# Sinkhorn potentials in PSUM banks of their own, with front, back and score banks packed

## The chip, the cores and the metric

The kernel runs on one core of a Trainium2 chip. Its engines are TensorE (PE, with its weight loads as PEld), VectorE (DVE), ScalarE (ACT), GpSimd (POOL) and SyncE (SP, which here only issues DMAs). They run their own instruction streams side by side and wait for one another by semaphores. SBUF is the working memory of 128 partitions; PSUM is the memory that PE writes its products to, eight banks of 512 fp32 values per partition. The metric is the device time of one execution in microseconds; lower is better.

## The reference

A LoRA pair per batch row, a sigmoid attention over it, a second LoRA pair, and a feed-forward part that mixes four streams with a matrix from 50 Sinkhorn steps. x is 128 x 64 x 1024, rank 16, four heads (and four streams) of 256.

```python
def _L0_cond_ref(x, A, B, adapter_ids):          # cond2 is the same with 64 adapters
    Bx = jnp.einsum('bni,bri->bnr', x, B[adapter_ids])
    return jnp.einsum('bnr,bor->bno', Bx, A[adapter_ids])
def _L0_attn_ref(x, bv_q, bv_k, bv_v):
    xh = x.reshape(B, T, H, HD)
    Q = xh * _ste_sign(bv_q); K = xh * _ste_sign(bv_k); V = xh * _ste_sign(bv_v)
    scores = jnp.einsum('bthd,bshd->bhts', Q, K) * scale
    attn = jnp.where(causal, jax.nn.sigmoid(scores * 4.0), 0.0)
    return jnp.einsum('bhts,bshd->bthd', attn, V).reshape(B, T, D)
def sinkhorn_log(logits, num_iters=50, tau=0.1):
    Z = logits / tau
    def step(carry, _):
        u, v = carry
        u = -jax.nn.logsumexp(Z + v[..., None, :], axis=-1)
        v = -jax.nn.logsumexp(Z + u[..., :, None], axis=-2)
        return ((u, v), None)
    (u, v), _ = jax.lax.scan(step, (u0, v0), None, length=num_iters)
    return jnp.exp(Z + u[..., :, None] + v[..., None, :])
def _L0_ffn_ref(x, ...):
    x_norm = x * jax.lax.rsqrt(jnp.mean(x * x, axis=-1, keepdims=True) + RMS_EPS)
    H_res = sinkhorn_log((x_norm @ W_res.T).reshape(B, T, n, n) + H_res_base)
    H_pre = jax.nn.softmax(x_norm @ W_pre.T + H_pre_base, axis=-1)
    H_post = jax.nn.softmax(x_norm @ W_post.T + H_post_base, axis=-1)
    H_res = (1.0 - g) * I + g * H_res
    y = jnp.einsum('btnc,btn->btc', x_streams, H_pre) @ W_branch
    x_mixed = jnp.einsum('btij,btjc->btic', H_res, x_streams)
    return (x_mixed + jnp.einsum('btc,btn->btnc', y, H_post)).reshape(B, T, nC)
x = x + _L0_attn_ref(_L0_cond_ref(x, ...), ...)
x = x + _L0_ffn_ref(_L0_cond2_ref(x, ...), ...)
```

## The kernel before

**Two loops of 16.** The 128 rows of the batch are 64 pairs in 16 groups of four pairs. The first loop (iterations b = 0 to 15) works in the rank-16 space: for group b + 1 the front (`xb`, `split`, `turn`, `query`, `score`), for group b the attention and what follows it (`magnitude`, `power`, `logarithm`, `minus`, `weight`, `mask`, `attend`, `cross`, `turn2`, `logit`). Early iterations also build tables, and `branch` adds one or two products of the second adapter table with W_branch in iterations 4 to 7 (one each) and 8 to 13 (two each). The second loop (slots 16 to 31, group g in slot 16 + g) loads x again, expands each pair by `spread_u2`, `turn_u` and `final`, and adds the sum to x (`add`, L1175), eight additions of 128 x 512 per slot, before the result is stored.

**Four Sinkhorn chains beside them.** Chain c holds the 4 x 4 matrices of 16 pairs (groups 4c to 4c + 3). A chain has 106 ticks (NTICK), and `rounds` places 9.64 of them in each slot from slot 4c + 4 on: chain 0 in slots 4 to 14, chain 1 in 8 to 18, chain 2 in 12 to 22, chain 3 in 16 to 26. An iteration of the first loop has 12 points at which the ticks that are due are set in, a slot of the second has 8. The ticks of several chains that are due together form a round. An ordinary tick is half a Sinkhorn step in four instructions: VectorE weighs the matrix with the last potential (`k_weigh`, L1016, 128 x 256: `kr` or `kc` times `uv`, repeated over rows or columns), VectorE sums (`k_add`, L1023, to 128 x 64), ScalarE takes the logarithm (`k_log`, L721) and then exp of its negative, the next potential (`k_recip`, L725, into `uv`). All these tiles are parts of the SBUF tensor `zone`. In a round VectorE does all weighings and then all sums; ScalarE all logarithms and then all exponentials.

**Order.** Each engine's order is written out in the program; nothing reorders it. An engine that waits holds up all that is behind it. The order of PE in an iteration is front of the next group, `branch`, `turn`, `query`, `attend`, `score` of the next group, `cross`, second `branch`, `turn2`, `logit`. ScalarE copies the branch product out of PSUM (L667) in its own fixed place, after `keep_o` for the second one. GpSimd masks half of the attention (L1229, SBUF to SBUF), fetches table rows and spreads them (L1198, L1209, L1220); in the second loop it makes `obd` (L1275) and `ubuf` (L1288) from SBUF operands.

**PSUM.** `ps` is all eight banks. Front products of even groups are in bank 0, of odd ones in bank 1; `attend` to `logit` use bank 2 or 3 in the same way, and `branch` takes the one of these that the current group doesn't use. The four score products of a group fill half of banks 4, 5, 6 and 7 each. In the second loop banks 0 and 1 take the turned `ubuf` and banks 4 to 7 the sums.

## Time and profile before

| | |
|---|---|
| median of 3 runs (lowest to highest) | 781.88 us (781.67 to 783.19) |
| the profiled execution: its time, its span | 781.15 us, 779.4 us |
| busy PE / PEld | 524.9 / 364.0 us |
| busy DVE / ACT / POOL | 518.1 / 315.9 / 205.3 us |
| granted TensorE clock, mean | 0.762 of full speed |
| moved by DMA | 166.19 MB, 213 GB/s |

Busy times are unions, so instructions that overlap in an engine's pipeline count once, while a mean is that of single instructions from start to end. "idle before" is time in which the engine did nothing ahead of an instruction, with what ended it. Matmuls of fp32 show as two instructions each.

### The profile page before, as it was taken

The page shows a single profiled execution, that of the slowest core. Times are in us where ns is not written, and L with a number is a line of the kernel's source. Part 1 is how long each engine was busy: PE and PEld are TensorE (multiplying, and loading weights), DVE is VectorE, ACT ScalarE, POOL GpSimd, SP SyncE. Part 2 cuts the span into 40 slices and gives each one's busy share as a digit, 9 for nine tenths or more (in the row PEclk, how much of TensorE's full clock was granted, in tenths as well). Part 3 has the DMA queues.
Part 4 walks back from the last instruction along what each step waited for, and adds up shares of the span by engine and source line. Part 5 has one row for each costly group of instructions (what it writes and reads, how often), then busy time and mean ns, then how long its engine had stood idle before and what let it go on. Part 6 is the DMA issues. An engine that isn't in the chain of part 4 may idle for free.

```text
span 779.4 us, 15032 instructions
## 1 busy us (share of the span) xinstructions
PE 524.9 (67%) x5260; PEld 364.0 (47%) x5260; DVE 518.1 (66%) x1218; ACT 315.9 (41%) x1120; POOL 205.3 (26%) x212
## 2 busy tenths in 40 slices
PE   4295577777756656734533477676878789889896
PEld 3274465555545544523421244343544455456553
DVE  5100233666677687687788769999999899994332
ACT  0032154355554456455465424354344444341110
POOL 0110366333320331230210432311321333344430
PEclk9787589766667666857575586757797789999999
DMA  7977539848342553533363004564668679999997
GB/s 289 360 293 247 165 85 307 281 137 261 130 136 64 182 178 90 198 136 92 116 221 129 27 28 154 171 234 167 228 235 296 209 275 339 314 337 339 408 381 290
DMA packets 92047, 166.19 MB, mean 213 GB/s; under 512 B 12406, under 2 KB 62339, under 8 KB 90883
## 3 DMA queue, kind: packets, MB, share of 16 engines
q1 hardware_dynamic: 86850, 146.70, 54.5%
q0 software_dynamic: 3840, 9.77, 4.0%
q10 hardware_dynamic: 1280, 8.75, 2.8%
q8 instruction: 42, 0.69, 0.4%
q14 instruction: 35, 0.28, 0.1%
HBM read 124.62 MB, written 44.76 MB: 217 GB/s over the span
## 4 chain that ended last, share of the span: by engine, by line
issue 32%; DVE 31%; PE 13%; POOL 10%; DMA 5%; SPq 4%; ACT 4%; DVEq 0%; POOLq 0%; ACTq 0%
DVE zone L1016 13%; DVE zone L1023 8%; DVE xt L1175 6%; PE ps L585 4%; PE ps L593 2%; DMA cbuf<-tab_t 2%; PE ps L388 2%; POOL m_g L1189 2%; POOL mbd L1198 2%; POOL c_g L1189 2%; POOL lg_g L1189 2%; ACT zone L721 2%; SPq L312 1%; SPq L251 1%; ACT zone L725 1%
## 5 line engine op out<-in xcount | busy, mean ns | idle before, releaser
L1016 DVE TENSOR_TENSOR zone<-zone 128x256 f32<-128x256 f32 x388 | 191.6, 523 | 66.2 <-ACT zone L725 65.1
L721 ACT ACTIVATE zone<-zone 128x64 f32<-128x64 f32 x396 | 100.1, 256 | 247.6 <-DVE zone L1023 237.9
L585 PE MATMUL ps<-cbuf 128*64 128x256 f32 x1024 | 150.9, 440 | 59.6 <-DVE xt L1175 23.4
L1023 DVE TENSOR_REDUCE zone<-zone 128x64 f32<-128x256 f32 x388 | 148.3, 413 | 4.0
L585 PEld LDWEIGHTS ps<-cbuf 128*64 128x64 f32 x1024 | 77.8, 156 | 118.7 <-issue 63.8
L1175 DVE TENSOR_TENSOR xt<-xt,ps 128x512 f32<-128x512 f32 x128 | 85.3, 680 | 51.6 <-PE ps L593 38.8
L1288 POOL TENSOR_TENSOR ubuf<-d_all,u_all 128x512 f32<-128x512 f32 x64 | 68.8, 1099 | 128.4 <-PE ps L563 105.6
L1229 POOL TENSOR_TENSOR prob<-prob,con 128x512 f32<-128x512 f32 x16 | 20.8, 1297 | 277.6 <-ACT prob L705 277.6
L725 ACT ACTIVATE zone<-zone 128x64 f32<-128x64 f32 x392 | 82.0, 245 | 3.8
L593 PE MATMUL ps<-av,obd 32*128 32x256 f32 x512 | 82.3, 444 | 0.0
L448 PE MATMUL ps<-xt,bt 128*32 128x128 f32 x2048 | 73.8, 312 | 12.1 <-issue 12.1
L448 PEld LDWEIGHTS ps<-xt,bt 128*32 128x32 f32 x2048 | 67.9, 148 | 18.2 <-issue 16.3
L593 PEld LDWEIGHTS ps<-av,obd 32*128 32x128 f32 x512 | 48.8, 206 | 33.5 <-issue 29.2
L832 ACT ACTIVATE cbuf<-ps 128x512 f32<-128x512 f32 x64 | 36.4, 584 | 50.9 <-PE ps L563 50.9
L946 DVE SCALAR_TENSOR_TENSOR prob<-ps,soft 128x512 f32<-128x512 f32 x32 | 21.9, 688 | 46.0 <-ACT soft L699 46.0
L458 PE MATMUL ps<-con,btc 128*128 128x128 f32 x16 | 6.4, 399 | 63.8 <-DVE xb L935 63.8
L495 PE MATMUL ps<-prob,bn 128*32 128x256 f32 x128 | 15.5, 571 | 49.1 <-issue 42.7
L563 PE MATMUL ps<-con,ubuf 128*128 128x128 f32 x256 | 44.0, 326 | 3.8 <-POOL ubuf L1288 2.4
L563 PEld LDWEIGHTS ps<-con,ubuf 128*128 128x128 f32 x256 | 34.4, 166 | 17.6 <-issue 14.6
L428 PE MATMUL ps<-ubuf,cbuf 128*128 128x256 f32 x128 | 41.4, 480 | 0.0
L1275 POOL TENSOR_TENSOR obd<-o_all,con 128x512 f32<-128x512 f32 x16 | 16.9, 1058 | 90.0 <-PE ps L593 82.2
L505 PEld LDWEIGHTS ps<-cbd,obd 128*128 128x128 f32 x128 | 26.1, 302 | 19.0 <-DVE obd L962 19.0
(126 smaller groups left out, 588.3 us busy)
## 6 DMA issues: line engine op xcount, KB each, us to landing
xt<-in_x SPq DMA_DIRECT2D x32, 1024.0 KB, 7.4
xt<-in_xrow SPq DMA_DIRECT2D x32, 1024.0 KB, 8.0
out<-xt SPq DMA_DIRECT2D x32, 1024.0 KB, 5.4
bt<-in_bx SPq DMA_DIRECT2D x256, 64.0 KB
cbuf<-tab_t SPq DMA_DIRECT2D x128, 128.0 KB, 3.1
zone<-in_b2g ACTq DMA_DIRECT2D x2, 2048.0 KB, 10.0
cbuf<-in_a2c ACTq DMA_DIRECT2D x4, 1024.0 KB, 11.0
tab_t<-av SPq DMA_DIRECT2D x8, 512.0 KB
```

The lines of the kernel that those rows point to most:

```text
L428: mm = pe.matmul(ps[:, 2 + u, (j - j0) * HD:(j - j0 + 1) * HD], a2_tab[:, c * D + g * P:c * D + (g + 1) * P], wbr[:, k * HD:(k + 1) * HD], ...
L448: mm = pe.matmul(ps[32 * j:32 * j + 32, u, w * P:(w + 1) * P], bt[:, u, w, 32 * j:32 * j + 32, c], xt[:, u, j, c * P:(c + 1) * P], start=( ...
L563: mm = pe.transpose(ps[:, j % 2, h * P:(h + 1) * P], ubuf[:, j % 2, h * P:(h + 1) * P], ident)
L585: pe.matmul(ps[64 * q:64 * q + 64, 4 + j, h * HD:(h + 1) * HD], ut[:, u, j, n * P + 64 * q:n * P + 64 * q + 64], t2[:, u, 2 * j + q, :], s ...
L593: mm = pe.matmul(ps[:, 4 + j, h * HD:(h + 1) * HD], obd[rows, u, n * P:(n + 1) * P], av[rows, u, n * HD:(n + 1) * HD], start=False, stop=T ...
L721: act.activation((lrow if row else lcol)[c], small[c], ACT.Ln).then_inc(k_ln[c], 1)
L725: act.activation(uv[c], (lrow if row else lcol)[c], ACT.Exp, scale=-1.0).then_inc(k_uv[c], 1)
L1016: dve.tensor_tensor(t4(c), (kr if row else kc)[c] .rearrange("p (t i j) -> p t i j", i=4, j=4), bc(uv[c].rearrange("p (t j) -> p t j", j=4 ...
L1023: dve.tensor_reduce(s4(c), t4(c), AX, ALU.add).then_inc(k_sum[c], 1)
L1175: dve.tensor_tensor(v, v, ps[:, 4 + j, :], ALU.add).then_inc(f_ok[j], 1)
L1189: pool.indirect_dma_start(dst[:, g % 2, :], None, tab, bass.IndirectOffsetOnAxis(idx[:, g, k:k + 1], 0)).then_inc(done[g % 2], 16)
L1288: pool.tensor_tensor(ubuf[:, b, :].rearrange("p (k r j) -> p k r j", r=R, j=H), bc(d_all[:, pair, :].rearrange("p (k j) -> p k j", j=H), 2 ...
```

## The change

Each potential is written to one PSUM bank that at that time belongs to its chain alone, and read from there by the weighing. A table made from `rounds` (`uv_places`) says which: in iterations below 16 chain 0 has bank 1, chain 1 bank 6, chain 2 bank 7; from slot 16 on chain 1 has bank 2, chain 2 bank 3, and chain 3 bank 2 from slot 20 on. Before slot 20 chain 3's potentials stay in SBUF. The matrix that is weighed stays in SBUF.

To free the banks, all fronts share bank 0, all of `attend` to `logit` bank 2, and `branch` has bank 3; what waited for the group two before now waits for the group before. From group 8 on (PACKED) the four scores lie in two banks, two in each: PE makes the scores 0 and 2, waits until both are done, and makes 1 and 3; ScalarE's first magnitude waits for all four. PE waits ahead of its first sum in slot 16 until the last potentials in banks 6 and 7 have been weighed, and VectorE does slot 16's first round before the first addition. In ScalarE's rounds each chain's logarithm is followed by its exponential.

```diff
+PACKED = 8
+def uv_bank(slot, c):
+    if slot < NGRP:
+        return (1, 6, 7, None)[c]
+    if c == 3 and slot < 20:
+        return None
+    return (None, 2, 3, 2)[c]
...
+PLACE = uv_places()
+BORROWED = ((1, 6), (2, 7))
...
+        def score_of(g, j):
+            return ps[:, 4 + j // 2, H * T * (j % 2):H * T * (j % 2 + 1)] if g >= PACKED \
+                else ps[:, 4 + j, 0:H * T]
...
+        def uv_at(c, n):
+            bank = PLACE[c, n]
+            return uv[c] if bank is None else ps[:, bank, 0:4 * CP]
...
             def xb(g, w):
-                    if body:
-                        pe.wait_ge(q_ok[u], body)
-                        pe.wait_ge(bt_ok[u], body)
+                    if g:
+                        pe.wait_ge(q_ok[1 - u], body + u)
+                        pe.wait_ge(bt_ok[1 - u], body + u)
...
             def score(g):
-                for j in range(4):
-                    pe.matmul(ps[:, 4 + j, 0:H * T], btc[32 * j:32 * j + 32, u, 0:P],
+                for j in (0, 2, 1, 3) if g >= PACKED else range(4):
+                    if g >= PACKED and j == 1:
+                        pe.wait_ge(s_mm[u], 4 * body + 2)
+                    pe.matmul(score_of(g, j), btc[32 * j:32 * j + 32, u, 0:P],
                               qt[32 * j:32 * j + 32, u, :], start=True,
                               stop=True).then_inc(s_mm[u], 1)
...
             def attend(g):
-                if body:
-                    pe.wait_ge(ms_ok[u], body)
+                if g:
+                    pe.wait_ge(ms_ok[1 - u], body + u)
...
-                if doubles(g):
-                    pe.wait_ge(tw_ev, doubles(g))
...
-                    if b:
-                        pe.wait_ge(ms_ok[f % 2], (b - 1) // 2 + 1)
-                    branch(doubles(b), f % 2)
+                    branch(doubles(b))
...
+            def last_weighed():
+                for c, bank in BORROWED:
+                    pe.wait_ge(k_w[c], weighed(last_in(c, bank) + 1))
             for k in range(2):
                 turn_u(0, k)
+            last_weighed()
...
             def magnitude(g, k):
-                act.wait_ge(s_mm[u], 4 * body + 2 * k + 2)
+                act.wait_ge(s_mm[u], 4 * body + (4 if g >= PACKED else 2 * k + 2))
...
             def k_recip(c, n, row):
-                act.activation(uv[c], (lrow if row else lcol)[c], ACT.Exp, scale=-1.0
+                act.activation(uv_at(c, n), (lrow if row else lcol)[c], ACT.Exp, scale=-1.0
...
                 for turn in rounds(slot, k, pts):
                     for c, m in turn:
                         tick_first(c, m)
-                    for c, m in turn:
                         tick_last(c, m)
...
             def k_weigh(c, n, row):
-                                  bc(uv[c].rearrange("p (t j) -> p t j", j=4), 2,
+                                  bc(uv_at(c, n - 1).rearrange("p (t j) -> p t j", j=4), 2,
...
+                    if g == 0 and k == 0:
+                        ticks(NGRP, 0, C_PTS)
                     add(g, k // 4, k % 4)
-                    ticks(NGRP + g, k, C_PTS)
+                    if g or k:
+                        ticks(NGRP + g, k, C_PTS)
```

ScalarE at the start of iteration 11, with chains 0 and 1 in its rounds. Before, the logarithms (L721) and exponentials (L725) of a round:

```order
L686 ACTIVATE soft<-ps 128x512 x2
L721 ACTIVATE zone<-zone 128x64 x2
L725 ACTIVATE zone<-zone 128x64 x2
L693 ACTIVATE soft<-soft 128x512
L721 ACTIVATE zone<-zone 128x64 x2
L725 ACTIVATE zone<-zone 128x64 x2
L699 ACTIVATE soft<-soft 128x512
L693 ACTIVATE soft<-soft 128x512
L721 ACTIVATE zone<-zone 128x64
L725 ACTIVATE zone<-zone 128x64
L699 ACTIVATE soft<-soft 128x512
```

The same place now; the logarithm is L773, the exponential L777, and `power` and `logarithm` of the scores L745 and L751:

```order
L738 ACTIVATE soft<-ps 128x512 x2
L773 ACTIVATE zone<-zone 128x64
L777 ACTIVATE ps<-zone 128x64
L773 ACTIVATE zone<-zone 128x64
L777 ACTIVATE ps<-zone 128x64
L745 ACTIVATE soft<-soft 128x512
L773 ACTIVATE zone<-zone 128x64
L777 ACTIVATE ps<-zone 128x64
L773 ACTIVATE zone<-zone 128x64
L777 ACTIVATE ps<-zone 128x64
L751 ACTIVATE soft<-soft 128x512
L745 ACTIVATE soft<-soft 128x512
```

A round of two chains was two logarithms and two exponentials; it is now two pairs, and the exponential writes `ps`.

PE in iteration 7, with the semaphores that it waits for, from `attend` (L495) on; `score` is L478, `cross` L505 and L508. Before:

```order
L495 MATMUL ps<-prob,bn 32x256 [waits ms_ok1,bt_ok1,tw_ev,p_ok21,p_ok1]
L495 MATMUL ps<-prob,bn 32x256 x3
L478 MATMUL ps<-qt,btc 128x256 [waits s_min1,q_ok0]
L478 MATMUL ps<-qt,btc 128x256 x3
L505 MATMUL ps<-cbd,obd 128x64 [waits bdc_ok1,oc_ok1,obd_ok1]
L505 MATMUL ps<-cbd,obd 128x64 x3
```

Now (`attend` L545, `score` L530, `cross` L555 and L558):

```order
L545 MATMUL ps<-prob,bn 32x256 [waits bt_ok1,ms_ok0,p_ok21,p_ok1]
L545 MATMUL ps<-prob,bn 32x256 x3
L530 MATMUL ps<-qt,btc 128x256 [waits s_min1,q_ok0]
L530 MATMUL ps<-qt,btc 128x256
L530 MATMUL ps<-qt,btc 128x256 [waits s_mm0]
L530 MATMUL ps<-qt,btc 128x256
L555 MATMUL ps<-cbd,obd 128x64 [waits bdc_ok1,oc_ok1,obd_ok1]
L555 MATMUL ps<-cbd,obd 128x64 x3
```

The four scores stood together; now PE waits for its own first two (s_mm) before the others, and the cross product stands behind that.

VectorE where the first loop ends and slot 16 begins. Before, with the weighing L1016, the sum L1023 and the addition L1175:

```order
L988 TENSOR_REDUCE ms_all<-gy 128x4
L1016 TENSOR_TENSOR zone<-zone 128x256 x2
L1023 TENSOR_REDUCE zone<-zone 128x64 x2
L1175 TENSOR_TENSOR xt<-xt,ps 128x512
L1016 TENSOR_TENSOR zone<-zone 128x256 x2
L1023 TENSOR_REDUCE zone<-zone 128x64 x2
L1175 TENSOR_TENSOR xt<-xt,ps 128x512
```

Now, with the weighing L1067, the sum L1074 and the addition L1226:

```order
L1039 TENSOR_REDUCE ms_all<-gy 128x4
L1067 TENSOR_TENSOR zone<-zone,ps 128x256 x2
L1074 TENSOR_REDUCE zone<-zone 128x64 x2
L1067 TENSOR_TENSOR zone<-zone,ps 128x256 x2
L1074 TENSOR_REDUCE zone<-zone 128x64 x2
L1226 TENSOR_TENSOR xt<-xt,ps 128x512 x2
L1067 TENSOR_TENSOR zone<-zone,ps 128x256 x2
```

A round that stood behind the first addition stands ahead of it, and two additions follow each other. The weighing has `ps` among its operands.

## Rows read from the trace of the kernel before

**Rows 1.** Busy time by stretch: stretch, us, each engine, clock, DMA share, GB/s.
```profile
453.60:636.90 183.30, 134.99 (x797) 79.20 (x798) 167.33 (x387) 80.13 (x342) 43.13 (x40) 0.76 0.57 201
636.90:704.40 67.50, 61.06 (x454) 37.41 (x450) 61.96 (x112) 26.54 (x88) 25.23 (x24) 0.93 0.93 326
704.40:779.40 75.00, 62.74 (x506) 38.90 (x504) 25.59 (x41) 8.79 (x16) 22.56 (x22) 0.98 0.94 353
```
**Rows 2.** VectorE's waits from 453.6 to 704.4: total us, times, longest.
```profile
DVE zone L1016 <- ACT zone L725: 18.6, 32, 0.9
DVE xt L1175 <- PE ps L593: 7.7, 1, 7.7
```
**Rows 3.** Single lines of VectorE: durations min/median/max ns; idle before, times.
```profile
L1016 DVE TENSOR_TENSOR zone<-zone x388: 359/421/2969, 145.0 to 699.3; 128x256 f32<-128x256 f32 x194
  ACT zone L725: 65.1, 91
...
L1175 DVE TENSOR_TENSOR xt<-xt,ps x128: 627/679/690, 453.6 to 773.1; 128x512 f32<-128x512 f32 x128
...
L956 DVE TENSOR_TENSOR prob<-prob,con x16: 677/683/2523, 89.2 to 433.8; 128x512 f32<-128x512 f32 x16
```
**Rows 4.** Timeline of VectorE and GpSimd in slot 17: start, us, instruction.
```profile
502.70 2.97 DVE L1016 TENSOR_TENSOR zone<-zone 128x256 f32<-128x256 f32 x1
...
503.31 2.07 POOL L1288 TENSOR_TENSOR ubuf<-d_all,u_all 128x512 f32<-128x512 f32 x2
```
**Rows 5.** The weighing in four stretches, from 135.1, 453.6, 570.7 and 636.9.
```profile
L1016 DVE TENSOR_TENSOR zone<-zone 128x256 f32<-128x256 f32 x200 | 90.3, 478 | 47.1 <-ACT zone L725 46.5
...
L1016 DVE TENSOR_TENSOR zone<-zone 128x256 f32<-128x256 f32 x97 | 47.5, 532 | 9.3 <-ACT zone L725 9.2
...
L1016 DVE TENSOR_TENSOR zone<-zone 128x256 f32<-128x256 f32 x53 | 25.7, 516 | 5.8 <-ACT zone L725 5.7
...
L1016 DVE TENSOR_TENSOR zone<-zone 128x256 f32<-128x256 f32 x36 | 25.1, 699 | 4.1 <-ACT zone L725 3.7
```
**Rows 6.** Timeline of iteration 10, PE and VectorE, around the second branch product.
```profile
286.66 1.24 PE L478 MATMUL ps<-qt,btc 32*128 32x256 f32 x8
...
287.49 3.05 DVE L1016 TENSOR_TENSOR zone<-zone 128x256 f32<-128x256 f32 x2
...
288.15 1.94 PE L505 MATMUL ps<-cbd,obd 128*128 128x64 f32 x8 [0.25 <-issue]
...
290.31 3.73 PE L428 MATMUL ps<-ubuf,cbuf 128*128 128x256 f32 x8
...
295.20 0.42 DVE L1016 TENSOR_TENSOR zone<-zone 128x256 f32<-128x256 f32 x1 [1.85 <-ACT zone L725]
```
**Rows 7.** Timeline of ScalarE in iteration 11: two chains, then one.
```profile
301.38 0.58 ACT L721 ACTIVATE zone<-zone 128x64 f32<-128x64 f32 x2 [0.49 <-DVE zone L1023]
301.86 0.39 ACT L725 ACTIVATE zone<-zone 128x64 f32<-128x64 f32 x2
...
304.31 0.26 ACT L721 ACTIVATE zone<-zone 128x64 f32<-128x64 f32 x1 [1.02 <-DVE zone L1023]
304.60 0.26 ACT L725 ACTIVATE zone<-zone 128x64 f32<-128x64 f32 x1
```
**Rows 8.** Timeline of VectorE where the loops meet.
```profile
442.34 2.95 DVE L1016 TENSOR_TENSOR zone<-zone 128x256 f32<-128x256 f32 x2
...
453.63 0.69 DVE L1175 TENSOR_TENSOR xt<-xt,ps 128x512 f32<-128x512 f32 x1 [7.69 <-PE ps L593]
454.24 0.75 DVE L1016 TENSOR_TENSOR zone<-zone 128x256 f32<-128x256 f32 x2
...
455.56 0.68 DVE L1175 TENSOR_TENSOR xt<-xt,ps 128x512 f32<-128x512 f32 x1
```
**Rows 9.** ScalarE's copies of 128 x 128, from PSUM and from SBUF.
```profile
L675 ACT ACTIVATE bn<-ps x16: 262/268/273, 42.2 to 410.1; 128x128 f32<-128x128 f32 x16
...
L770 ACT ACTIVATE zone<-zone x4: 294/310/310, 147.0 to 474.6; 128x128 f32<-128x128 f32 x4
```

More of the change, by code:

```diff
@@ L69, in rounds, with uv_places, last_in, weighed @@
         yield [(c, n0 + r) for c, n0, n1 in todo if n0 + r < n1]
+def uv_bank(slot, c):
[4 more added lines that the diff above has]
+    return (None, 2, 3, 2)[c]
+def uv_places():
+    place = {}
+    for slot in range(2 * NGRP):
+        pts = A_PTS if slot < NGRP else C_PTS
+        for k in range(pts):
+            for turn in rounds(slot, k, pts):
+                for c, m in turn:
+                    if m == 3 or 4 <= m < 52:
+                        place[c, m - 3] = uv_bank(slot, c)
+                    elif m == 54 or 55 <= m < 103:
+                        place[c, m - 4] = uv_bank(slot, c)
+    return place
+PLACE = uv_places()
+BORROWED = ((1, 6), (2, 7))
+def last_in(c, bank):
+    return max(n for n in range(2 * HALF) if PLACE.get((c, n)) == bank)
+def weighed(n):
+    return n if n < HALF else n - 1
 def program(nc, io):
@@ L419, in l_table, with branch @@
                 mm.then_inc(tl_t, 1)
-            def branch(d, u):
+            def branch(d):
                 g, j0 = d // 2, 2 * (d % 2)
@@ L550, in _ @@
                 if BRANCH[b] == 2:
-                    branch(doubles(b) + 1, f % 2)
+                    branch(doubles(b) + 1)
                 turn2(b)
@@ L658, in l_table, with branch @@
                                    ACT.Copy).then_inc(tl_ev2, 1)
-            def branch(d, u):
+            def branch(d):
                 g, j0 = d // 2, 2 * (d % 2)
@@ L804, in _ @@
                 if BRANCH[b]:
-                    branch(doubles(b), (b + 1) % 2)
+                    branch(doubles(b))
                 ticks(b, 4, A_PTS)
@@ L816, in _ @@
                 if BRANCH[b] == 2:
-                    branch(doubles(b) + 1, (b + 1) % 2)
+                    branch(doubles(b) + 1)
                 ticks(b, 9, A_PTS)
```

45 lines of the change are left out of this document (24 added, 21 removed).

## The prediction

> **What bounds the kernel now.** The page's busy times show no engine that is full over the whole span, so I read the stretches next [rows 1]. From 453.6 to 704.4 us (slots 16 to 26 of the second loop, with chains 1 to 3 beside it) VectorE is busy 167 of 183 and 62 of 67.5 us. The last five slots, without chains, take 75.0 us, 15.0 each, at a DMA share of 0.94. The list of waits says what VectorE waits for between 453.6 and 704.4 us [rows 2]: ScalarE's exponential, and once the first sum of PE. PE and the DMAs hold nobody up there, so what VectorE saves in that stretch comes off the time, until a slot is down at about 15 us. From 135.1 to 442.3 us (iterations 4 to 15 of the first loop, chains 0 to 2) it idles 47 us ahead of weighings alone [rows 5]: there the engines wait for each other in turn, and what VectorE saves may only be waited for elsewhere.
>
> Then the single line that the change touches, the weighing (L1016: matrix times potential). Its median is 421 ns, its longest 2969 [rows 3]. The timeline shows a long one [rows 4]: begun at 502.70, it ends at 505.67, 0.29 us after two GpSimd multiplications that began behind it have ended at 505.38. GpSimd's work stops it. The addition of slot 16 on (L1175), one operand in SBUF and one in PSUM, has 679 ns as median and 690 as longest over 128 runs from there to the end [rows 3], though GpSimd works there too; the causal mask (L956), both operands in SBUF, goes from 683 to 2523. So what is stopped is an instruction with two SBUF operands, and the change takes one of them to PSUM for all but 35 of the 392 places that read a potential (chain 3 before slot 20, by the new table).
>
> **What it saves: the stalls.** Each stretch's mean less 421 ns, times its count [rows 5]: 200 x 57 = 11.4 us (135.1 to 442.3), 97 x 111 = 10.8 (453.6 to 570.7), 53 x 95 = 5.0 (570.7 to 636.9), 36 x 278 = 10.0 (636.9 to 704.4); 2 weighings at 442.34 lose 2.95 - 0.75 = 2.2 [rows 8].
> - 570.7 to 636.9: VectorE is the bound, all potentials go to PSUM: 5.0 (bounds 3 and 5).
> - 636.9 to 704.4: four slots in 67.5 us. Without stalls they would take 57.5, below the tail's 15.0 each; so they stop at 60.0, and I give back 1.5 because the slots behind will no longer find their loads waiting: 6.0 (bounds 3 and 8).
> - 453.6 to 570.7: 34 of the 97 weighings are chain 3's and stay in SBUF. They stand last in their round, so a stop that chains 1 and 2 escape is met by chain 3 a moment later; the long one at 502.70 is chain 3's own. I take 2.0 of 10.8 (bounds 0 and 7.0, chain 3's share by count taken off).
> - 135.1 to 442.3: most stops come while GpSimd spreads the tables after its mask, and there VectorE is ahead anyway. In the iteration shown [rows 6] two weighings take 3.05 us at 287.49, yet VectorE still idles 1.85 us at 295.20: ScalarE stands behind the eviction of the branch product, which PE makes from 290.31 on. Such a stop returns nothing. I take the ones ahead of the mask or with no idle time behind them, about a third: 4.0 (bounds 0 and 11.4).
>
> **The handover at 442.3 us** [rows 8]. The stop there delays the reductions, ScalarE's pair and the copy that PE waits for; but that copy also waits for PE's transposes of what GpSimd makes meanwhile, so I take less than half of the 2.2: 0.9. The new code also sets slot 16's first round ahead of the first addition. That round took 455.56 - 454.24 = 1.3 us behind it, and now lies in the 7.7 us in which VectorE waited for PE: 1.3 (together bounds 0 and 3.5). PE's new wait for two weighings is met by then: they need only potentials that iteration 15 has made, and VectorE idles there.
>
> **What it adds on PE: the scores.** From group 8 on the four score products share two banks: two run, PE waits for both, then the other two run. Before, all four ran side by side in 1.24 us [rows 6]. Two and two give 2 x 1.24 = 2.5 us, so scores begun at 286.66 end at 289.2, where the cross product queued behind them began at 288.15: 1.05 us later. Behind it stand the branch product, ScalarE's eviction, and with it the idle VectorE at 295.20; nothing covers it. It counts in iterations 7 to 13 (in 14 no branch follows, and I charge nothing). In 11 to 13 more chains stand ahead of the operand that the cross product needs, and I charge half: 4 x 1.05 + 3 x 0.5 = 5.7 lost (bounds 0 and 7.4). The later first magnitude costs nothing, since ScalarE reads the scores only at the start of the next iteration, behind the branch and the logits.
>
> **ScalarE's pairing.** A round of two chains: logarithms from 301.38, exponentials from 301.86, the last ending at 302.25 [rows 7]. An exponential alone follows its own logarithm's start by 0.29 (304.31, 304.60). Paired, chain one's starts at 301.67 instead of 301.86, 0.19 earlier; chain two's logarithm then waits 0.16 for its turn and its exponential ends at 302.36, 0.11 later. VectorE starts 0.19 sooner and waits 0.11 at the second weighing: 0.08 a round, more with three chains. Beyond 453.6 us an addition lies between the rounds and hides either order. Over some 15 rounds that follow each other closely before 442.3 I take 1.5 gained (bounds: 1 lost, as ScalarE's next work starts 0.11 later, to 4 gained).
>
> **Potentials written to and read from PSUM.** No row shows ScalarE writing there. The nearest: with 128 x 128 it takes 268 ns reading PSUM and 310 reading SBUF [rows 9]. VectorE waited 91 times for an exponential in all [rows 3]; 42 ns either way over these is +/-3.8 us. I take 0, as nothing shows a side. Reading: L1175 with a PSUM operand and L956 without have medians of 679 and 683 for 512 elements [rows 3], so no price there. The Trainium skill (VectorE: DVE Perf Modes, "The TRN2 errata") sets a PSUM source at 120 cycles of fixed cost against 58 from SBUF, 65 ns more by estimate. The two medians disagree with it. By that rule the sum below would come out near no change.
>
> **Nothing for the rest.** Front and back now use one bank each, with waits for the group before. PE reaches the front after the previous group's last product, when that group's query has long been copied; and the attention product waits for VectorE's mask, which stands behind the previous group's last reduction anyway. The waits on the branch that fall away were not what held PE.
>
> **Sum**, against the profiled execution: 781.15 - 5.0 - 6.0 - 2.0 - 4.0 - 0.9 - 1.3 - 1.5 + 5.7 = 766.15. Its time is 0.73 below the median of the three runs, so 766.9.
>
> **Rivals.**
> - *More is on the path*: all 11.4 us before 442.3 return (7.4 more), and the cross product's operand is later than the scores even now (5.7 back): 753.8. For: VectorE and ScalarE alternate there. Against: the 1.85 us left idle after a 2.3 us stop. 12%.
> - *The transfers take it back*: GpSimd and PE run ahead, but loads already keep the DMA engines 0.93 busy from 636.9 to 704.4 [rows 1]; only 2 of 6.0 stays there and 2 of 5.0 before it: 773.9. Against: no wait for a DMA is in the list for that stretch. 8%.
> - *Slower: the read from PSUM starts late.* Place: every weighing that VectorE or a chain is bound by, about 151 after 453.6 and 100 rounds before. Price: 0.25 us for each ns, so 60 ns eat the 15.0 us, and more than 66 make it slower. For: a potential's layout (runs of 4, repeated) read from PSUM is in no row. Against: both medians above. At 75 ns, 785.7. 3%. The skill's errata section just named is this case at 65 ns: 783.2.
> - *It doesn't do what it says*: GpSimd still stops the weighing through the matrix, which stays in SBUF. Then 5.0 + 6.0 + 2.0 + 4.0 + 0.9 = 17.9 stay: 784.8. Against: the addition has one SBUF operand too and never passes 690 ns. 3%.
>
> **How the numbers follow.** Forecast 74%. Its own spread, from the bounds (the third of the early stops and the scores being the widest), is 757 to 775, which takes in the transfer rival; the first rival's middle lies below and the two slow ones above, some 18% in all. A measurement tells 0.2%, 1.6 us, from no change. Faster: 74 + 12 + 7 = 93%; the same 2%; slower 5%.
>
> **What would show it.** Weighings near 421 ns on average from 570.7 us on, and none over 500 but chain 3's before slot 20; the slots there about 20 us (three) and 15 us (four); the score products in two halves, 2.5 us together, in the iterations from 7 on, and the idle time of VectorE at the end of those iterations grown by a microsecond; the first addition less than 11 us behind the start of the handover, with a whole round ahead of it. I am wrong if weighings from PSUM have a median over 450 ns, if stalls remain on them, if the scores still take 1.2 us, or if waits for DMA appear before slot 24.

## The result and the profile after

The changed kernel takes 754.15 us (753.74 to 760.06) against 783.19 of the kernel before beside it: a ratio of 0.9657, with a 95% interval of 0.962 to 0.9694. The forecast was 766.9 with a range of 757 to 775. The direction was right and the size was not: the gain is 28 to 29 us instead of 15, and the time lies 2.9 us below the range. Some executions of a kernel are slower at a lower granted clock (six of ten of the moved round alone below, one of ten of the kernel before again), and the times given are those of the others.

The busy time by stretch, with the columns of [rows 1], after the change. The stretches begin at the first addition of slot 16, at slot 23 and at slot 27, as in [rows 1]; the profiled execution is the one of 760.06 us:

```profile
457.40:626.20 168.80, 123.78 (x792) 72.73 (x794) 156.33 (x384) 84.75 (x336) 41.46 (x40) 0.81 0.62 218
626.20:684.90 58.70, 56.63 (x445) 35.42 (x444) 51.50 (x111) 25.71 (x88) 24.62 (x24) 0.97 0.99 358
684.90:758.30 73.40, 64.30 (x520) 39.85 (x520) 25.74 (x41) 8.68 (x16) 22.60 (x22) 0.98 0.97 374
```

The first stretch lost 14.5 us, the four slots behind it 8.8, the last five 1.6. Slots 23 to 26, which still carry chain 3, now take 14.7 us each, as long as the five without a chain (73.40 / 5 = 14.7). VectorE was busy for 61.96 of 67.5 us there [rows 1] and is now for 51.50 of 58.70.

The weighing, over the whole kernel (minimum, median and longest in ns), as in [rows 3]. The two forms of the weighing now stand apart:

```profile
L1067 DVE TENSOR_TENSOR zone<-zone,ps x353: 358/415/425, 149.8 to 680.2; 128x256 f32<-128x256 f32 x177
L1067 DVE TENSOR_TENSOR zone<-zone x35: 409/419/2977, 470.8 to 564.6; 128x256 f32<-128x256 f32 x35
```

No weighing with its potential in PSUM passes 425 ns; the 35 of chain 3 that are left in SBUF still reach 2977. Reading PSUM has no price that shows (medians of 415 and 419). What VectorE waits for between the first addition and slot 27, as in [rows 2]:

```profile
DVE zone L1067 <- ACT ps L777: 10.4, 22, 0.7
DVE xt L1226 <- PE ps L640: 8.0, 3, 6.7
DVE zone L1067 <- ACT zone L777: 3.9, 6, 0.8
DVE xt L1226 <- DMA xt<-in_xrow: 1.1, 1, 1.1
```

The handover between the loops, as in [rows 8]:

```profile
447.56 0.74 DVE L1067 TENSOR_TENSOR zone<-zone,ps 128x256 f32<-128x256 f32 x2
...
449.22 0.85 DVE L1067 TENSOR_TENSOR zone<-zone,ps 128x256 f32<-128x256 f32 x2 [0.26 <-ACT ps L777]
...
457.43 1.29 DVE L1226 TENSOR_TENSOR xt<-xt,ps 128x512 f32<-128x512 f32 x2 [6.71 <-PE ps L640]
```

The stop of 2.95 us is a normal 0.74, the moved round (449.22) lies in the time in which VectorE waits for PE anyway, and the first addition starts 9.9 us behind the first of these rows instead of 11.3.

**Where the time went, by stage.** I add up stages from the traces, since whole times of one kernel scatter by some 6 us for a reason of their own (below). An iteration ends with the reduction that fills ms_all, a slot begins with its first addition. The row of slots 16 to 19 begins where iteration 15 ends, so the handover is in it. Two traces of each kernel, in us:

| stage | before | before, again | after | after, again | gain of the means | predicted |
|---|---|---|---|---|---|---|
| iterations 0 to 3 | 135.1 | 141.5 | 140.5 | 133.0 | 1.6 | 0 |
| iterations 4 to 15 | 307.3 | 305.3 | 307.1 | 308.3 | -1.4 | -0.2 |
| slots 16 to 19 | 128.3 | 126.6 | 116.0 | 115.9 | 11.5 | 4.2 |
| slots 20 to 22 | 66.2 | 67.9 | 62.5 | 62.8 | 4.4 | 5.0 |
| slots 23 to 31 | 142.4 | 143.1 | 132.1 | 131.5 | 10.9 | 6.0 |

Slots 16 to 19 gave 7.3 us more than predicted, slots 23 to 31 4.9 more. The runs go after these two.

### The profile page after: what moved, and what is told of

It is laid out like the page before. It is cut to its first block, busy times and chain, and to the rows that moved or that the text cites. A ratio compares the mean times of both kernels' runs of the same rounds, so it can differ in the third digit from the quotient of the medians.

```text
span 758.3 us, 15023 instructions
## 1 busy us (share of the span) xinstructions
PE 534.6 (71%) x5260; PEld 372.3 (49%) x5260; DVE 484.4 (64%) x1218; ACT 326.7 (43%) x1120; POOL 200.9 (26%) x212
## 4 chain that ended last, share of the span: by engine, by line
issue 30%; DVE 27%; PE 16%; POOL 9%; ACT 6%; DMA 6%; SPq 5%; DVEq 0%; POOLq 0%; ACTq 0%
DVE zone L1067 11%; DVE zone L1074 7%; DVE xt L1226 6%; PE ps L632 5%; DMA cbuf<-tab_t 3%; PE ps L640 3%; ACT zone L773 2%; ACT ps L777 2%; PE ps L437 2%; POOL mbd L1253 2%; POOL m_g L1244 2%; POOL lg_g L1244 2%; POOL c_g L1244 2%; SPq L361 1%; SPq L300 1%
## 5 line engine op out<-in xcount | busy, mean ns | idle before, releaser
L773 ACT ACTIVATE zone<-zone 128x64 f32<-128x64 f32 x396 | 98.8, 250 | 188.0 <-DVE zone L1074 187.5
L632 PE MATMUL ps<-cbuf 128*64 128x256 f32 x1024 | 144.9, 428 | 49.5 <-ACT cbuf L883 21.2
L1067 DVE TENSOR_TENSOR zone<-zone,ps 128x256 f32<-128x256 f32 x353 | 139.7, 416 | 58.5 <-ACT ps L777 57.2
L1074 DVE TENSOR_REDUCE zone<-zone 128x64 f32<-128x256 f32 x388 | 148.4, 413 | 4.0
L1226 DVE TENSOR_TENSOR xt<-xt,ps 128x512 f32<-128x512 f32 x128 | 85.2, 679 | 51.4 <-PE ps L640 44.0
L1343 POOL TENSOR_TENSOR ubuf<-d_all,u_all 128x512 f32<-128x512 f32 x64 | 66.6, 1065 | 111.9 <-PE ps L610 90.5
L498 PE MATMUL ps<-xt,bt 128*32 128x128 f32 x2048 | 84.7, 342 | 15.4 <-issue 15.4
L498 PEld LDWEIGHTS ps<-xt,bt 128*32 128x32 f32 x2048 | 77.6, 156 | 23.0 <-issue 20.2
L777 ACT ACTIVATE ps<-zone 128x64 f32<-128x64 f32 x357 | 81.2, 228 | 11.2
L640 PE MATMUL ps<-av,obd 32*128 32x256 f32 x512 | 78.0, 425 | 0.0
L545 PE MATMUL ps<-prob,bn 128*32 128x256 f32 x128 | 16.0, 585 | 43.0 <-issue 22.2
L508 PE MATMUL ps<-con,btc 128*128 128x128 f32 x16 | 6.5, 407 | 51.9 <-DVE xb L986 51.9
L610 PE MATMUL ps<-con,ubuf 128*128 128x128 f32 x256 | 39.6, 303 | 2.2 <-POOL ubuf L1343 2.2
L610 PEld LDWEIGHTS ps<-con,ubuf 128*128 128x128 f32 x256 | 30.7, 153 | 14.4 <-issue 13.2
L555 PEld LDWEIGHTS ps<-cbd,obd 128*128 128x128 f32 x128 | 26.1, 302 | 16.8 <-DVE obd L1013 9.0
```

The costliest lines, as they stand in the source:

```text
L498: mm = pe.matmul(ps[32 * j:32 * j + 32, 0, w * P:(w + 1) * P], bt[:, u, w, 32 * j:32 * j + 32, c], xt[:, u, j, c * P:(c + 1) * P], start=( ...
L610: mm = pe.transpose(ps[:, j % 2, h * P:(h + 1) * P], ubuf[:, j % 2, h * P:(h + 1) * P], ident)
L632: pe.matmul(ps[64 * q:64 * q + 64, 4 + j, h * HD:(h + 1) * HD], ut[:, u, j, n * P + 64 * q:n * P + 64 * q + 64], t2[:, u, 2 * j + q, :], s ...
L640: mm = pe.matmul(ps[:, 4 + j, h * HD:(h + 1) * HD], obd[rows, u, n * P:(n + 1) * P], av[rows, u, n * HD:(n + 1) * HD], start=False, stop=T ...
L773: act.activation((lrow if row else lcol)[c], small[c], ACT.Ln).then_inc(k_ln[c], 1)
L777: act.activation(uv_at(c, n), (lrow if row else lcol)[c], ACT.Exp, scale=-1.0).then_inc(k_uv[c], 1)
```

## The experiments

The ratios are to runs of the kernel before on the same chip.

**The whole change again, and taken apart by place.** Four runs: the changed kernel; all potentials back in SBUF; potentials in PSUM in the first loop only; and the kernel before with potentials in PSUM in the second loop only.

```diff
 # all back in SBUF: the rest of the change alone
-    if slot < NGRP:
-        return (1, 6, 7, None)[c]
-    if c == 3 and slot < 20:
-        return None
-    return (None, 2, 3, 2)[c]
+    return None
...
-BORROWED = ((1, 6), (2, 7))
+BORROWED = ()
 # first loop only
     if slot < NGRP:
         return (1, 6, 7, None)[c]
-    if c == 3 and slot < 20:
-        return None
-    return (None, 2, 3, 2)[c]
+    return None
 # second loop only, on the kernel before
+    if slot < NGRP:
+        return None
+    if c == 3 and slot < 20:
+        return None
+    return (None, 2, 3, 2)[c]
...
-                act.activation(uv[c], (lrow if row else lcol)[c], ACT.Exp, scale=-1.0
+                act.activation(uv_at(c, n), (lrow if row else lcol)[c], ACT.Exp, scale=-1.0
```

> The changed kernel once more, for a second profile. Both theories: 754 us (753 to 757). The first profile was taken at 760.06 us with TensorE at 0.75 of its clock in iterations 1 to 3 (13.4 us each against 11 before). If that is chance, this profile shows 11 us there and 754; if the single front and back banks cause it, it shows 13.4 us again.

Measured: 756.4 (753.24 to 759.59), ratio 0.9628 (0.9571 to 0.9684). Iterations 1 to 3 take 35.5 us here and 40.4 in the first trace of the same kernel, so their length is chance.

> The changed kernel with every potential left in SBUF: packed banks, serial scores, paired log and exp and the moved round all stay. Theory S (the gain is GpSimd's stops of VectorE, the rest costs 5.7 for the scores and gives 2.8 back): 786 us (783 to 789). Rival P (pairing and moved round give a third of the gain or more): 775 us or less.

Measured: 784.79, ratio 0.9968 (0.9927 to 1.0008), as S has it. The potentials carry the gain. But by stage the rest of the change isn't nothing: iterations 4 to 15 take 311.3 us (4 to 6 more than before), slots 16 to 19 take 121.3 (5 to 7 less).

> The changed kernel with potentials in PSUM in the first loop alone; everything else of the change stays. Against the kernel with none in PSUM it tells what the first loop's stops cost. Theory S as predicted: a third of 11.4 us, 4 us less than with none in PSUM (782 us). If most of these stops lie on the path: 11 us less (775 us).

Measured: 773.78, ratio 0.9831 (0.9769 to 0.9894), near the second of the two figures; by stage, though, the gain in the first loop is the small one. Iterations 4 to 15 take 307.3 us, 4.0 less than with all potentials in SBUF, and slots 16 to 19 take 118.8, 2.5 less: 1.9 of that lie ahead of the first addition, where the handover's stop is gone. The rest of the distance is scatter. The whole time alone would have led me to "most of the stops are on the path".

> The kernel before with potentials in PSUM in the second loop alone (banks 2 and 3, free there), nothing else changed. Theory S: all of the gain behind 453 us but the moved round, about 20 us: 763 us (760 to 766). Rival P: only the stops of VectorE that were seen there less chain 3's share, about 13 us, as paired order and moved round give the rest: 770 us.

Measured: 760.72, ratio 0.9686 (0.9626 to 0.9745), as S has it. Slots 16 to 19 take 120.5 us, and slots 23 to 31 135.0, which is 7.8 less than the mean of before and 3.1 more than the changed kernel's. So potentials in the second loop alone save 6.9 us in slots 16 to 19 against the mean of the two traces of before, where the prediction had 2.0.

**ScalarE's pairing, the scores, and chain 3 one slot earlier.**

```diff
 # ScalarE's old order in a round
                     for c, m in turn:
                         tick_first(c, m)
+                    for c, m in turn:
                         tick_last(c, m)
 # scores 1 and 3 behind the second turns
-            def score(g):
+            def score(g, part=0):
-                for j in (0, 2, 1, 3) if g >= PACKED else range(4):
+                for j in ((0, 2), (1, 3))[part] if g >= PACKED else range(4):
...
+                if more and f >= PACKED:
+                    score(f, 1)
 # chain 3 in bank 2 from slot 19
-    if c == 3 and slot < 20:
+    if c == 3 and slot < 19:
```

> The changed kernel with ScalarE's old order in a round: all logarithms, then all exponentials. The changed kernel's own profiles have 307.2 and 308.3 us in iterations 4 to 15 and 116.0 us in slots 16 to 19. Theory P (the prediction's term): pairing gives 1.5 us before 442 us and nothing behind it, so iterations 4 to 15 take 308 to 310 and slots 16 to 19 stay within 1 us of 116; in all 1 to 2 us slower than the changed kernel. Rival Q: pairing is what shortened slots 16 to 19 beyond the potentials (the run without any potential in PSUM has 121.3 there against 128.2 before): then they take 119 to 122 here, and the whole is 4 to 6 us slower. Rival N: pairing does nothing, all within 0.5 us.

Measured: 755.33 (752.44 to 761.08), ratio 0.9673 (0.9603 to 0.9742). Iterations 4 to 15 take 307.2 us and slots 16 to 19 116.3, both as in the changed kernel: N by these figures, and before 442 us pairing did nothing that the runs can tell. But the 116.3 have a handover that was 0.5 and 1.1 us shorter in this one trace. From the first addition to slot 20 the old order takes 107.0 us, the changed kernel 106.2 and 105.5. What VectorE waits for ScalarE in that stretch, in the changed kernel and then in the old order:

```profile
DVE zone L1067 <- ACT zone L777: 3.9, 6, 0.8
DVE zone L1067 <- ACT ps L777: 2.5, 7, 0.7
```

```profile
DVE zone L1068 <- ACT ps L777: 6.6, 12, 0.9
DVE zone L1068 <- ACT zone L777: 2.0, 3, 0.8
```

That is 6.4 us (in both traces of the changed kernel) against 8.6, and 9.2 in both traces of the kernel before. Pairing takes some 2 us of waiting out of these slots, of which about 1 shows in their length.

> The changed kernel with score products 1 and 3 of groups 8 to 15 moved behind the second set of turns, so that the cross product stands directly behind scores 0 and 2. Theory S (the prediction's 5.7 us for the scores): the cross product starts about a microsecond sooner in iterations 7 to 13, and iterations 4 to 15 take 302 to 304 us instead of 307 to 308; in all 3.5 to 5.7 us faster. Rival O: the operand of the cross product is later than the scores anyway, or the logits behind the moved scores hand the delay on; iterations 4 to 15 stay within 1 us of 307.5.

Measured: 748.14 (744.63 to 750.49), ratio 0.9566 (0.9509 to 0.9623), the fastest version that computes the whole output. Iterations 4 to 15 take 302.8 us, against 307.1 and 308.3: S. In iterations 7 to 13, in which the packed scores are made with a branch behind them, it is 192.9 against 198.1 and 198.7. Iteration 10 of the changed kernel, PE and VectorE:

```profile
292.51 2.54 PE L530 MATMUL ps<-qt,btc 32*128 32x256 f32 x8
...
294.98 1.97 PE L555 MATMUL ps<-cbd,obd 128*128 128x64 f32 x8
...
302.03 0.42 DVE L1067 TENSOR_TENSOR zone<-zone,ps 128x256 f32<-128x256 f32 x1 [3.86 <-ACT ps L777]
```

The same iteration with the scores split:

```profile
284.02 1.23 PE L530 MATMUL ps<-qt,btc 32*128 32x256 f32 x4
...
285.47 1.94 PE L555 MATMUL ps<-cbd,obd 128*128 128x64 f32 x8 [0.23 <-issue]
...
290.92 0.70 PE L530 MATMUL ps<-qt,btc 32*128 32x256 f32 x4
```

The packed scores took 2.54 us where they took 1.24 [rows 6], and the cross product began 2.47 us behind their start instead of 1.49. Split, it begins 1.45 behind, and the second pair is made at 290.92, where no branch product waits behind it.

> The changed kernel with chain 3's potentials in bank 2 from slot 19 on instead of 20. Chain 3's weighings in slot 19 lost 3.3 us (2.5 in the second profile) by GpSimd's stops in the changed kernel. Theory V (VectorE is the bound in slots 16 to 22, so a stop avoided comes off the time whole): no weighing of slot 19 is over 500 ns, the slot takes 21 to 22 us instead of 24.3, in all 2 to 3.3 us faster. Rival O: other two-operand instructions or ScalarE's exponential take it up; under 1 us.

Measured: 755.39 (753.26 to 756.61), ratio 0.9646 (0.9594 to 0.9699). Slot 19 takes 20.9 us instead of 24.3 and 23.6, and chain 3's weighings there lose 0.15 us instead of 3.3 and 2.5, as V has it. Slots 16 to 19 with the handover take 112.2 us, 3.7 less than in the changed kernel's mean, and slots 20 to 22 take 62.5 as there. The whole time doesn't show it: the run beside it, with ScalarE's old order, has the same 755.3. In the one trace the iterations up to 3 take 141.4 us, 5.0 more than in that run, and these scatter by more than the gain.

> Both edits together: score products 1 and 3 behind the second turns, and chain 3 in bank 2 from slot 19. They lie in different stretches, so if both of their theories hold the gains add to 6 to 9 us against the changed kernel in the same job (745 to 750 where that has 754); if only the one for slot 19 holds, 2 to 3.3 us; if neither, no difference.

Measured: 749.47 (747.61 to 752.48), ratio 0.9576 (0.9519 to 0.9632): the gain of the scores alone. Slots 16 to 19 take 112.4 us, 2.5 below the 114.9 with the scores alone, but again the whole time doesn't follow. Iterations 4 to 15 take 305.2 us here, only 2.5 less than in the changed kernel's mean; iterations 7 to 13 take 193.4, as with the scores alone, so the 2 us are lost in iterations 4 to 6, where no score is packed.

**The moved round, and late slots with little VectorE work.**

```diff
 # kernel before, with the new order at slot 16
+                    if g == 0 and k == 0:
+                        ticks(NGRP, 0, C_PTS)
                     add(g, k // 4, k % 4)
-                    ticks(NGRP + g, k, C_PTS)
+                    if g or k:
+                        ticks(NGRP + g, k, C_PTS)
 # changed kernel, chain 3 from slot 23 on for 1 pair of 16
-                dve.tensor_tensor(t4(c), (kr if row else kc)[c]
+                w = 1 if c == 3 and n >= 63 else CP
+                dve.tensor_tensor(t4(c)[:, 0:w], (kr if row else kc)[c]
...
-                dve.tensor_reduce(s4(c), t4(c), AX, ALU.add).then_inc(k_sum[c], 1)
+                w = 1 if c == 3 and n >= 63 else CP
+                dve.tensor_reduce(s4(c)[:, 0:w], t4(c)[:, 0:w], AX, ALU.add).then_inc(k_sum[c], 1)
```

> The kernel before once more, for its stage lengths: in its first trace slots 16 to 19 took 128.2 us and slots 20 to 26 133.6. If slots 16 to 19 are a steady quantity they are within 2 us of that. If a good part of what the change gained there was a chance of how VectorE and GpSimd met in the first trace, they are 121 to 125.

Measured: 781.98, ratio 0.9982 (0.9927 to 1.0036). Slots 16 to 19 take 126.6 us, within the 2 us, so the gain there is no chance of the first trace. But the last five slots take 72.7 us here instead of 75.0: the tail of 15.0 us a slot, on which the prediction built, was partly chance. The other scatter is in iterations 1 to 3. The kernel before there, first trace, then second:

```profile
100.50:135.10 34.60, 26.88 (x498) 21.49 (x494) 13.54 (x37) 15.48 (x34) 23.00 (x26) 0.94 0.68 215
```

```profile
100.90:141.50 40.60, 33.52 (x506) 26.77 (x502) 12.82 (x37) 15.76 (x34) 22.91 (x26) 0.75 0.63 202
```

The same program, the same work on VectorE, ScalarE and GpSimd, but TensorE's granted clock has a mean of 0.94 in one execution and 0.75 in the other, and the stretch is 6.0 us longer.

> The kernel before with slot 16's first round ahead of the first addition, and nothing else. Theory M (the miss in slots 16 to 19 is this move): slots 16 to 19 take 121 to 123 us instead of 128.2, as in the run without any potential in PSUM (121.3), in all 5 to 7 us faster. Rival P (the prediction's term): 1.3 us faster, slots 16 to 19 at 126 to 127.

Measured: 780.41 (772.98 to 782.01), ratio 0.9964 (0.989 to 1.0038): no difference in the whole time. Slots 16 to 19 take 124.0 us, 3.4 below the mean of the two traces of before: more than the term (1.3 for the round), less than M, and M's whole time did not come. The round moved ahead still meets GpSimd there (two weighings in 2.26 us at 447.88), and the first addition comes at 455.10:

```profile
447.88 2.26 DVE L1016 TENSOR_TENSOR zone<-zone 128x256 f32<-128x256 f32 x2 [0.47 <-ACT zone L725]
...
455.10 1.28 DVE L1175 TENSOR_TENSOR xt<-xt,ps 128x512 f32<-128x512 f32 x2 [4.30 <-PE ps L593]
```

> The kernel before with the potentials of slots 16 on in banks 2 and 3 (chain 3 before slot 20 in SBUF) and slot 16's first round ahead of the first addition; the first loop, its banks, its scores and ScalarE's order as before. If the change's gain lies in the second loop alone, and PSUM in the first loop only pays for the packed scores: slots 16 to 31 at 310 to 312 us, as in the changed kernel, against 336.8 before, and 752 to 756 in all. If the move adds nothing to the potentials: 760, and 118 to 121 us in slots 16 to 19.

Measured: 761.55 (761.2 to 765.61), ratio 0.9744 (0.9652 to 0.9837). The whole time is the one for "adds nothing"; the stages say otherwise. Slots 16 to 31 take 314.5 us, 4 below the run without the move (318.4) and 4 above the changed kernel (310.4 in the mean of its traces). Of these 4, 1.1 lie in slots 16 to 19 and 3 in slots 23 to 26 (61.1 us). Slots 16 to 19 take 117.1 us, 3.4 less than without the move. The iterations up to 3 took 4.9 us more here, which hides it in the whole time.

> The changed kernel in which chain 3's weighings and sums from slot 23 on work on one of the 16 pairs only (1/16 of the elements), so their results are not the reference's; VectorE loses some 25 of its 51.5 busy us in slots 23 to 26. Theory T (slots from 23 on are bound by transfers, DMA share 0.99 to 1.00 at 14.4 us a slot, not by VectorE): slots 23 to 26 stay at 57 to 58.5 us and the whole within 1 us of the changed kernel. Rival V (VectorE still bounds them): 50 to 54 us, in all 4 to 7 us faster.

Measured: 756.7 (753.25 to 760.51), ratio 0.965 (0.9557 to 0.9743). Slots 23 to 26, in the columns of [rows 1] (VectorE is the third busy time):

```profile
626.20:685.30 59.10, 57.90 (x444) 36.05 (x442) 33.81 (x111) 25.00 (x88) 26.02 (x26) 0.94 0.98 356
```

VectorE is busy for 33.81 us instead of 51.50, and the four slots take 59.1 us instead of 58.7. T: VectorE no longer holds them. But PE is busy for 57.90 of these 59.10 us and the DMA share is 0.98, so which of the two does was open.

**What holds the late slots.** Half of the stores left out from slot 23 on; three of four transposes left out; both.

```diff
 # half of the stores
-                    sp.dma_start(io["out"][n:n + 2].rearrange("n p c -> p n c"),
-                                 xt[:, u, 2 * k:2 * k + 2, :]).then_inc(out_ok[2 * u + k], 16)
+                    w = 1 if g >= 7 else 2
+                    sp.dma_start(io["out"][n:n + w].rearrange("n p c -> p n c"),
+                                 xt[:, u, 2 * k:2 * k + w, :]).then_inc(out_ok[2 * u + k], 16)
 # few transposes
-                    for h in range(H):
+                    for h in range(H - 1 if g >= 7 else 0, H):
```

> The changed kernel storing only one of the two rows of each store from slot 23 on, so half of the output of those slots is missing: about 1 MB of the 5 MB a slot moves. Slots 23 to 31 took 132.1 and 131.5 us in the changed kernel's traces (14.6 a slot), at a DMA share of 0.97 to 1.00. Theory D (transfers bound the late slots): they fall to 12 or 13 us a slot, 108 to 120 us in all nine. Theory P (TensorE's own work bounds them, gapless at 14.2 us a slot): 128 to 132 us. Both at once: 128 to 131, and only the kernel with both edits falls.

Measured: 750.52 (750.13 to 752.62), ratio 0.9622 (0.9577 to 0.9667); slots 23 to 31 take 128.4 us. The last five slots:

```profile
679.62:748.67 69.05, 63.60 (x518) 39.60 (x514) 25.70 (x41) 8.68 (x16) 22.60 (x22) 0.99 0.84 299
```

With the DMA share down to 0.84 a slot still takes 13.8 us, of which PE is busy for 12.7.

> The changed kernel with one instead of four transposes for each buffer from slot 23 on, so the output of those slots is not the reference's: TensorE is spared some 1.6 us of its 14.2 us a slot. Theory D: slots 23 to 31 stay at 130 to 132 us. Theory P: 116 to 120 us. Both at once: 128 to 131.

Measured: 752.67 (750.75 to 754.02), ratio 0.9644 (0.9596 to 0.9691); slots 23 to 31 take 132.0 us, as in the changed kernel (132.1 and 131.5). The last five slots, and what PE then waits for from slot 23 on:

```profile
676.92:749.90 72.98, 59.22 (x460) 34.37 (x456) 25.71 (x41) 8.80 (x16) 22.55 (x22) 0.96 0.95 365
```

```profile
PE ps L632 <- DMA cbuf<-tab_t: 10.0, 6, 4.1
```

PE works 5 us less in the last five slots than in the changed kernel, and from slot 23 on it waits 10.0 us for table rows, where the changed kernel's traces have 4.0 and 5.2.

> Both edits (half of the stores and one of four transposes from slot 23 on; that output is not the reference's). Theory D: as with half of the stores alone, 108 to 120 us. Theory P: as with few transposes alone, 116 to 120 us. Both at once: 112 to 118 us here, while each edit alone gives less than 4 us.

Measured: 745.55 (743.69 to 748.85), ratio 0.9543 (0.9498 to 0.9587); slots 23 to 31 take 122.5 us. The last five:

```profile
682.45:747.02 64.57, 57.52 (x460) 33.77 (x456) 25.71 (x41) 8.79 (x16) 22.56 (x22) 0.99 0.86 312
```

One edit alone gives 0 or 3.4 us in these nine slots, both give 9.3: "both at once" in kind. The size is short of the 112 to 118 expected, because only the last five slots fell (64.57 from 73.40). Slots 23 to 26 stay at 58.0 us even so; what holds them then, with PE busy 53.8 us and VectorE 51.5, was not tried.

## Why the prediction was wrong

Its terms beside what the runs showed (gain in us, a loss negative):

| step | predicted | shown by the runs |
|---|---|---|
| stops before 442 us | 4.0 | 4.0 (311.3 with all potentials in SBUF, 307.3 with the first loop's in PSUM, one trace each) |
| packed scores | -5.7 | -5.5 and -5.0 (iterations 7 to 13 take 198.4 in the changed kernel's mean, 192.9 and 193.4 with the scores split) |
| ScalarE's pairing | 1.5 before 442, 0 behind | none seen before 442 (307.2 without it); about 1 in slots 16 to 19 |
| stops 453.6 to 570.7 | 2.0 | 6.9 (120.5 against the mean of 128.3 and 126.6) |
| handover and moved round | 2.2 | 4.5: 3.4 for the move (117.1 against 120.5), 1.1 for the handover's stop (first addition 9.8 and 10.4 behind the end of iteration 15, against 11.2) |
| stops 570.7 to 636.9 | 5.0 | 4.4 |
| stops from 636.9, less what the tail gives back | 6.0 | 10.9, of which 7.8 with the second loop's potentials alone (135.0) |

**The step that failed first is "a stop that chains 1 and 2 escape is met by chain 3 a moment later".** It treats a stop as something that waits for its victim. Slot 17 of the changed kernel, VectorE and GpSimd, the place that answers to [rows 4]:

```profile
502.02 2.07 POOL L1343 TENSOR_TENSOR ubuf<-d_all,u_all 128x512 f32<-128x512 f32 x2
502.07 0.67 DVE L1226 TENSOR_TENSOR xt<-xt,ps 128x512 f32<-128x512 f32 x1
502.66 0.41 DVE L1067 TENSOR_TENSOR zone<-zone,ps 128x256 f32<-128x256 f32 x1
...
503.29 0.42 DVE L1122 TENSOR_REDUCE zone<-zone 128x64 f32<-128x256 f32 x1 [0.22 <-ACT zone L783]
503.72 0.66 DVE L1067 TENSOR_TENSOR zone<-zone 128x256 f32<-128x256 f32 x1
```

GpSimd's two multiplications last from 502.02 to 504.09, as long as in [rows 4]. In that time VectorE makes an addition and a weighing from PSUM and a sum at full speed, and chain 3's weighing, in SBUF, begins at 503.72, when only 0.37 us of it are left: it loses 0.24 us, where the one at 502.70 lost 2.55 [rows 4]. A stop is a window of time. Work that is not stopped uses the window up for what stands behind it. Chain 3 does meet a whole one now and then:

```profile
553.20 0.41 DVE L1067 TENSOR_TENSOR zone<-zone,ps 128x256 f32<-128x256 f32 x1
553.53 2.98 DVE L1067 TENSOR_TENSOR zone<-zone 128x256 f32<-128x256 f32 x1
554.14 2.07 POOL L1343 TENSOR_TENSOR ubuf<-d_all,u_all 128x512 f32<-128x512 f32 x2
```

By my count over the weighings of slots 16 to 19 (duration less 420 ns, where that is over 150), chain 3's lost 7.2 us in the first trace of before and 5.5 in the second; with the second loop's potentials in PSUM they lost 3.1, and in the changed kernel 6.2 and 5.5. It took over none of the 3.8 us that chains 1 and 2 lost. And VectorE is the bound there, as the prediction said: with the second loop's potentials alone all weighings of these slots lose 3.1 us, instead of 10.9 and 9.2 in the two traces of before, and the slots are 7.8 and 6.1 shorter, which is the same difference. That the 6.9 came near the prediction's upper bound of 7.0 is luck: the bound took chain 3's share off by count, a third, but chain 3 lost 7.2 of the 10.9, and in that run it lost less of its own.

In the changed kernel the weighings of these slots lose 4.3 us less than before, by the means of two traces each, and from the first addition to slot 20 they are 10.3 us shorter (106.2 and 105.5, from 117.0 and 115.4). The rest of it adds up from the traces: VectorE waits 2.8 us less for ScalarE's exponentials (6.4, from 9.2), other instructions of chain 3 lose 2.0 less, and the moved round is 1.3. The Trainium skill (SBUF — State Buffer, "Who interferes with whom") says that a VectorE instruction with two SBUF inputs contends with a GpSimd instruction that reads SBUF, and that one with at most one, outside the 2-port modes, does not; the trace agrees, with 425 ns as the longest of 353 weighings of the second kind.

**The second is "so they stop at 60.0", with the 1.5 us given back.** The tail's 15.0 us a slot was taken as a floor, though its DMA share was 0.94 [rows 1]: not full, so no floor. Slots 23 to 26 took 58.8 and 57.5 us, and the last five 73.4 and 74.0 where the sum had 76.5. The 1.5 us to be given back didn't come, and the tail's 75.0 was itself long: the second trace of the kernel before has 72.7. Scaling the 15.0 by its share, to 14.1, would have missed as far on the other side, as the four slots take 14.7 and 14.4 each. That the floor was one of transfers was half of it: taking bytes away gave 3.4 us, taking products away none, both 9.3. The rival in which transfers take the gain back had half of the mechanism, and the wrong level.

Not all of the 10.9 is shown to be the stops'. The two runs with potentials in the second loop alone and no other bank changed take 135.0 and 134.6 us there; the two with all of the second loop's potentials in SBUF and the rest of the change take 139.6 and 139.8, some 3 less than before. Against the changed kernel the first pair lacks 3 us, and they lie in slots 23 to 26, which take 61.0 and 61.1 in those runs. TensorE's granted clock in these four slots is 0.94 in both, 0.97 and 1.00 in the changed kernel, and 0.93 and 0.86 in the traces of before. How much of these 3 is the clock's stays open.

**The moved round was priced too low, and pairing at nothing behind 453.6 us.** The handover's stop came near its term of 0.9: 1.1, or 1.9 by the runs without and with the first loop's potentials in PSUM. The moved round gives 3.4 us on the kernel before and 3.4 with potentials in PSUM; I had priced it by the length of the round behind the addition (1.3). Most of the other 2 are stops again, of instructions of chain 3 that the prediction didn't look at. GpSimd and VectorE in slot 16, with the second loop's potentials in PSUM and the round in its old place:

```profile
454.94 2.78 POOL L1317 TENSOR_TENSOR ubuf<-d_all,u_all 128x512 f32<-128x512 f32 x2 [5.77 <-PE ps L592]
455.58 1.22 DVE L1063 TENSOR_TENSOR zone<-zone,base 128x384 f32<-128x384 f32 x1
456.84 1.03 DVE L1066 TENSOR_SCALAR zone<-zone 128x256 f32<-128x256 f32 x1
...
469.93 2.06 POOL L1317 TENSOR_TENSOR ubuf<-d_all,u_all 128x512 f32<-128x512 f32 x2
470.27 1.88 DVE L1127 TENSOR_TENSOR zone<-zone 128x128 f32<-128x128 f32 x1
```

The same instructions of VectorE with the round moved:

```profile
458.59 0.56 DVE L1063 TENSOR_TENSOR zone<-zone,base 128x384 f32<-128x384 f32 x1
459.18 0.29 DVE L1066 TENSOR_SCALAR zone<-zone 128x256 f32<-128x256 f32 x1
...
469.80 2.25 DVE L1045 TENSOR_TENSOR zone<-zone 128x256 f32<-128x256 f32 x1
473.25 0.29 DVE L1127 TENSOR_TENSOR zone<-zone 128x128 f32<-128x128 f32 x1
```

The three lose 3.0 us in the first run and nothing in the second; against that one weighing of chain 3 takes 2.25 us where it took 0.88. So 1.6 of the 2 are a matter of how VectorE and GpSimd meet. One of the three stopped, the TENSOR_SCALAR, has a single SBUF operand, so the prediction's "what is stopped is an instruction with two SBUF operands" is too narrow. Of the pairing the prediction said that behind 453.6 us an addition "hides either order"; VectorE's waits above, 6.4 us against 8.6, show that it doesn't.

**What held.** The scores were late by 0.98 us in iteration 10, against 1.05 predicted, and the term for all of them is within a microsecond. The early stops gave the 4.0 us that were taken, though from one trace each of two runs whose iterations 4 to 6 differ by 1.2 the other way, so the exact hit is luck. And PSUM reads had no price: medians of 415 and 419 ns for the same work. By the Trainium skill (VectorE: DVE Perf Modes, "The TRN2 errata") a PSUM source would cost some 65 ns more, by an estimate; here the measurement decides against it. The first rival, *more is on the path*, gives the measured time almost to the microsecond (753.8) by a mechanism that did not happen: it has 11.4 us from the first loop and free scores, and the first loop gave about 4 and paid about 5. A time that fits confirms no cause; the stages tell.

## What to carry to other kernels

A stop by another engine's work is a window in time: what stands in it and isn't stopped goes on, so count the windows that an instruction of the stopped kind will still fall into, don't hand every escaped stop to the next one in line, and look for other instructions of that kind in the stretch. Take the length of a stretch as a floor for another only if a resource is full in it; when one stretch is nearly full on two engines, easing either alone gives back little. Price a moved or packed step in its own stretch, and compare kernels stage by stage where whole times scatter by more than the term in question.

## What the runs showed of the hardware

ScalarE writes its exponential into PSUM a little faster than into SBUF. The exponential of the kernel before, then of the changed kernel (minimum, median, longest in ns):

```profile
L725 ACT ACTIVATE zone<-zone x392: 238/240/261, 144.7 to 700.8; 128x64 f32<-128x64 f32 x196
```

```profile
L777 ACT ACTIVATE ps<-zone x357: 205/228/233, 149.5 to 681.4; 128x64 f32<-128x64 f32 x179
```

The medians are 12 ns apart, where the prediction took no difference with bounds of 42 ns either way. The weighing at 553.53 began 0.61 us ahead of GpSimd's multiplications and still ended 0.30 us behind them: having started first did not protect it. Nor is GpSimd always untouched: in the run with the round in its old place its pair at 454.94, beside two of chain 3's instructions, took 2.78 us, and the one at 469.93 took 2.06. And the granted clock of one and the same stretch (iterations 1 to 3) differed between executions of one program, 0.94 against 0.75, with 34.6 and 40.6 us for the stretch.
